# K and Q terms in four buffers, expert tables in four stages, the routing of the last two batches spread over 24 quarter tiles

## What was changed

**Buffers.** `HELD` becomes 4. The fourth pair Q3, K3 is new; Q2, K2 now share their memory with `w1_in1`, `w2_in1`, so the first load of W1 for tile 1 waits for S2 of batch 6. The split weights of even tiles go to Q0, K0 (W1) and Q3, K3 (W2), of odd tiles W1 to Q1, K1. In the table `FRONT` the offset of `k` goes from -8 to -11 (with its split and stack), that of `q` from -6 to -7.

**Table.** There are four stages: `SURE = (3, 2, 2)` tiles after groups 2, 3 and 4 in steps 68, 72 and 82, and the rest in step 93. `LIST_OPS = 80` is more than a stage has, so each stage runs in one go.

**Routing.** The steps end with 98, so 24 quarters (tiles 0 to 5) stand in them. What is left of batch 7's attention and the routing of groups 4 and 5 is set two or more quarters apart. SP's loads of tiles 2 to 6 and POOL's additions of tiles 0 to 3 get steps of their own. The second normalisation of batch 7 goes from DVE to POOL.

```diff
-    EARLY, NEXT = 3, 4
-    WHOLE = TOP * NT * P // TS - EARLY - NEXT
+    SURE = (3, 2, 2)
+    EARLY = sum(SURE)
+    WHOLE = TOP * NT * P // TS - EARLY
...
-    HELD = 3
+    HELD = 4
...
-    FRONT = dict(load=-16, ln1=-13, norm1=-11, residual=-10, k=-8, k_split=-7, k_stack=-7, xn=-8, xT=-7,
-                 q=-6, q_split=-5, q_stack=-5, mask_q=-3, v=-1, v_out=0, mrep=7, mx=8)
+    FRONT = dict(load=-16, ln1=-13, norm1=-11, residual=-10, k=-11, k_split=-10, k_stack=-10, xn=-8, xT=-7,
+                 q=-7, q_split=-6, q_stack=-6, mask_q=-3, v=-1, v_out=0, mrep=7, mx=8)
...
-        7: dict(div=75, divide=75, ao=76, aT=76, o=77, add=77, store=78, ln2=78, norm2=78, y=79, yT=79)}
+        7: dict(div=77, divide=77, ao=79, aT=79, o=81, add=81, store=83, ln2=81, norm2=82, y=84, yT=84)}
...
-        5: dict(logits=80, less_max=80, gate_exp=80, gates=81, compare=81, rank=81, tags=82, count=82, places=83,
-                rows=83, scatter=84)}
-    LISTED = {0: (2, 68), 1: (4, 78), 2: (5, 84)}
-    START, LAST = -16, 85
+        5: dict(logits=86, less_max=86, gate_exp=88, gates=88, compare=88, rank=89, tags=89, count=91, places=91,
+                rows=91, scatter=92)}
+    LISTED = {0: (2, 68), 1: (3, 72), 2: (4, 82), 3: (5, 93)}
+    START, LAST = -16, 98
...
-        SP_TILES = {69: (0, 1), 76: (2,), 79: (3,)}
+        SP_TILES = {69: (0, 1), 74: (2,), 77: (3,), 80: (4,), 85: (5,), 88: (6,)}
...
-        POOL_TILE = 82
+        POOL_TILES = {82: 0, 86: 1, 91: 2, 95: 3}
...
-                    if now["norm2"] < NB - 2:
+                    if now["norm2"] != NB - 2:
                         normalise(1, now["norm2"])
...
+        LIST_OPS = 80
...
-                if "total" in now and now["total"] < 2:
+                if "total" in now and s < UNIT_STEP:
                     for _ in lists_of(now["total"]):
                         pass
+                elif "total" in now:
+                    working = lists_of(now["total"])
...
                 if s >= UNIT_STEP:
+                    for _ in range(LIST_OPS):
+                        next(working, None)
                     dve_unit(s - UNIT_STEP)
```

More of the change, by code:

```diff
@@ L197, in build @@
         Bq = [sb(top, f"Bq{i}", [P, TT, L], BF16) for i in range(3)]
-        Q = [sb(top, f"Q{i}", [P, MP, L], F32R) for i in range(HELD)]
-        K = [sb(top, f"K{i}", [P, MP, L], F32R) for i in range(HELD)]
+        QK = [[sb(top, f"Q{i}", [P, MP, L], F32R), sb(top, f"K{i}", [P, MP, L], F32R)] for i in (0, 1, 3)]
+        with ExitStack() as held:
+            QK.insert(2, [sb(held, "Q2", [P, MP, L], F32R), sb(held, "K2", [P, MP, L], F32R)])
+        Q, K = zip(*QK)
+        w1_in, w2_in = [], []
+        for i in (1, 0):
+            w1_in.insert(0, sb(top, f"w1_in{i}", [P, KC, F])[:])
+            w2_in.insert(0, sb(top, f"w2_in{i}", [P, MF, E])[:])
         xT = sb(top, "xT", [P, KC, L])
@@ L343, in stage_of @@
         def stage_of(i):
-            return 1 if i < EARLY else 2 if i < EARLY + NEXT else 3
+            return 1 + sum(i >= sum(SURE[:k + 1]) for k in range(len(SURE)))
         def act_loads(s):
@@ L374, in sp_tile @@
                 sp.wait_ge(st_zero.sem, 16)
+            for k, n in ((1, 5), (2, 6)):
+                if i == sum(SURE[:k]):
+                    sp.wait_ge(st_list[n % KEPT].sem, 16 * TT * TOP * (n // KEPT + 1))
             if i == EARLY:
-                for n in range(5, 7):
-                    sp.wait_ge(st_list[n % KEPT].sem, 16 * TT * TOP * (n // KEPT + 1))
-            if i == EARLY + NEXT:
                 sp.wait_ge(st_list[7 % KEPT].sem, 2 * 16 * TT * TOP)
@@ L530, in pool_experts @@
         def pool_experts():
-            for i in range(1, NTILE):
+            for i in range(len(POOL_TILES), NTILE):
                 add_to_output(i)
@@ L664, in lists_of @@
             yield
-            if stage < 2:
-                n, start = ((EARLY, 0), (NEXT, EARLY))[stage]
+            if stage < len(SURE):
+                n, start = SURE[stage], sum(SURE[:stage])
                 yield from assign(n, start, TS, origins[0], avail[0])
@@ L714, in lists_of @@
             yield
-            yield from assign(WHOLE, EARLY + NEXT, TS, origins[0], avail[0])
-            done(dve.tensor_copy(table[:, 1, EARLY + NEXT:EARLY + NEXT + WHOLE], picked[:, 0:WHOLE]))
+            yield from assign(WHOLE, EARLY, TS, origins[0], avail[0])
+            done(dve.tensor_copy(table[:, 1, EARLY:EARLY + WHOLE], picked[:, 0:WHOLE]))
             yield
-            yield from assign(PARTS, EARLY + NEXT + WHOLE, P, origins[1], avail[1])
-            table_done.after(dve.tensor_copy(table[:, 1, EARLY + NEXT + WHOLE:], picked[:, 0:PARTS]))
+            yield from assign(PARTS, EARLY + WHOLE, P, origins[1], avail[1])
+            table_done.after(dve.tensor_copy(table[:, 1, EARLY + WHOLE:], picked[:, 0:PARTS]))
             yield
+        LIST_OPS = 80
         def w1_low(i, h):
@@ L784, in dve_unit, with dve_experts @@
                 scaled_sum(i - 1)
-        def dve_experts():
-            working = lists_of(2)
+        def dve_experts(working):
             for u in range(UNITS_IN_STEPS, 4 * NTILE):
-                for _ in range(8):
+                for _ in range(LIST_OPS):
                     next(working, None)
@@ L1016, in dve_attention @@
                 if s >= UNIT_STEP:
+                    for _ in range(LIST_OPS):
+                        next(working, None)
                     dve_unit(s - UNIT_STEP)
+            return working
         def w1_high(i, h):
```

41 lines of the change are left out of this document (21 added, 20 removed).

## The program it belongs to

```python
x = x + xattn(layernorm(x), ctx, ctx)          # q, k, v, 16 heads of 16, softmax, Wo, bo
def ffn(x):                                     # x: [2048, 256] after a second layernorm
    gate = softmax(flat_x @ w_gate.T)           # 8 experts
    topk_scores, topk_idx = top_k(gate, 2)
    cw = (one_hot(topk_idx, 8) * topk_scores[..., None]).sum(axis=1)
    h = gelu(einsum('td,edh->teh', flat_x, W1) + b1)
    y = einsum('teh,ehd->ted', h, W2) + b2
    return einsum('ted,te->td', y, cw)
x = x + ffn(layernorm(x))
```

## Where the time went without the edit

| | us |
|---|---|
| median of 3 runs | 562.02 (560.26 to 562.11) |
| the profiled execution, its own time | 559.71 |
| span in its profile (first to last instruction) | 557.4 |
| PE busy | 465.8 (84%) |
| DVE busy | 375.6 (67%) |
| ACT busy | 336.9 (60%) |
| POOL busy | 163.7 (29%) |

### Its profile

How to read it: one execution, slowest core, us unless ns; L and a number is a source line. 1 busy time by engine, 2 the same in 40 slices (tenths; PEclk the granted TensorE clock), 3 DMA queues, 4 the chain that set the end, 5 groups by cost and what they waited for, 6 DMA issues and landing times.

```text
span 557.4 us, 10523 instructions
## 1 busy us (share of the span) xinstructions
PE 465.8 (84%) x3741; PEld 397.6 (71%) x3741; DVE 375.6 (67%) x837; ACT 336.9 (60%) x571; POOL 163.7 (29%) x197
## 2 busy tenths in 40 slices
PE   5888888888988966674677699699999999999993
PEld 3455555555656643454577699699999999999993
DVE  3566564766667773656578499658887888878872
ACT  2124655655556524267375287568887888888880
POOL 5206030433320287240115025403332142222223
PEclk9997999999998987588797799989999999999997
DMA  6682424232312022293347168987788788788832
GB/s 212 202 221 99 148 71 136 90 135 75 107 64 75 22 98 81 82 354 118 95 143 221 38 184 252 220 282 224 240 239 253 220 266 280 233 255 274 251 55 28
DMA packets 68427, 92.57 MB, mean 166 GB/s; under 512 B 6901, under 2 KB 55189, under 8 KB 68373
## 3 DMA queue, kind: packets, MB, share of 16 engines
q1 hardware_dynamic: 59140, 80.92, 44.4%
q0 software_dynamic: 7152, 9.46, 8.8%
q10 hardware_dynamic: 2080, 1.49, 0.9%
HBM read 63.01 MB, written 14.26 MB: 139 GB/s over the span
## 4 chain that ended last, share of the span: by engine, by line
PE 55%; issue 16%; DVE 12%; ACT 7%; POOL 5%; DMA 2%; SPq 2%; ACTq 1%; another core or an unknown queue 0%; DVEq 0%; POOLq 0%
PE S L1208 17%; PE bank L1223 15%; PE bank L1268 6%; DVE nmax L855 5%; PE bank L1276 5%; PE S L1308 4%; POOL lists L567 3%; PE bank L1343 2%; PE S L1381 2%; ACT hf L1058 2%; PE S L1331 1%; ACT Q L1027 1%; PE bank L1190 1%; ACT W2p L1039 1%; PE bank L1260 1%
## 5 line engine op out<-in xcount | busy, mean ns | idle before, releaser
L1208 PE MATMUL S<-xgT,Q 128*128 128x256 f32 (+1 forms) x736 | 140.8, 292 | 3.7 <-issue 3.6
L526 POOL DMA_INDIRECT out<-y,slot x39 | 72.5, 1859 | 193.9 <-DVE y L772 128.6
L1208 PEld LDWEIGHTS S<-xgT,Q 128*128 128x128 f32 x736 | 119.5, 201 | 7.0 <-issue 6.8
L855 DVE TENSOR_REDUCE nmax<-S 128x4 f32<-128x1024 f32 x64 | 78.4, 1224 | 65.6 <-PE S L1308 60.1
L1208 PE MATMUL S<-xgT,K 128*128 128x256 f32 (+1 forms) x368 | 106.4, 289 | 2.7 <-issue 2.7
L1058 ACT ACTIVATE hf<-S,b1c 128x256 f32<-128x256 f32 (+1 forms) x184 | 70.5, 435 | 53.7 <-PE S L1208 51.4
L1133 ACT ACTIVATE prob<-S 128x1024 f32<-128x1024 f32 x64 | 65.5, 1024 | 44.1 <-PE S L1331 38.7
L758 DVE TENSOR_TENSOR hp<-hf,hp 128x512 fp32r<-128x512 f32 (+1 forms) x92 | 55.8, 608 | 36.6 <-ACT hp L1071 36.3
L1208 PEld LDWEIGHTS S<-xgT,K 128*128 128x128 f32 x368 | 73.8, 201 | 0.0
L725 DVE TENSOR_TENSOR K<-w_in,Q 128x1024 fp32r<-128x1024 f32 x46 | 56.3, 1225 | 21.6 <-ACT Q L1027 20.7
L1223 PE MATMUL bank<-W2p,hp 128*128 128x256 f32 x528 | 68.9, 287 | 1.4 <-DVE y L768 1.2
(11 more groups left out here) (182 smaller groups left out, 718.4 us busy)
## 6 DMA issues: line engine op xcount, KB each, us to landing
w_in<-in_W SPq DMA_DIRECT2D x46, 1024.0 KB
K<-flat_k SPq DMA_DIRECT2D x24, 256.0 KB, 2.5
Q<-flat_q SPq DMA_DIRECT2D x24, 256.0 KB
xg<-lists SPq DMA_DIRECT2D x16, 265.0 KB
b_in<-in_b SPq DMA_DIRECT2D x23, 128.0 KB, 6.5
lists<-zero SPq DMA_DIRECT2D x9, 265.0 KB
cin<-in_ctxT SPq DMA_DIRECT2D x8, 256.0 KB, 2.9
xin<-in_x SPq DMA_DIRECT2D x8, 256.0 KB, 3.4
```

Source lines behind the costliest of these rows:

```text
L526: st_y[i % 4].after(pool.indirect_dma_start(out=out, out_offset=bass.IndirectOffsetOnAxis(ap=slot[i % 4][:, t:t + 1], axis=0), in_=y[i % 2 ...
L855: max_done.after(dve.tensor_reduce(nmax[n % 4][:, :, :, m].rearrange("p t r -> p r t"), S1[:].rearrange("p r (t k) -> p r t k", t=TT), AX. ...
L1208: ins = pe.matmul(h_bank[pair][:, u, 0:n], W1p[k][a][:, kc, m * P:(m + 1) * P], xgT[k][c][:, kc, 0:n], start=(j == 0), stop=(j == len(term ...
```

## Expected

PE bounds the last stretch; PE or DVE's maximum the attention steps; ACT, then DVE the middle. Span 557.4 - 14.5 (attention) - 13.2 (middle) = 529.7, plus 2.3 outside the span: 532 us, range 522 to 547.

## Measured

Run time went down by 3.6%.

The changed kernel takes 542.5 us where the kernel before took 561.3 (medians of ten runs each); the ratio of the two is 0.9644, with a 95% interval from 0.9606 to 0.9682, which makes 541.3 of 561.3. The profiled execution took 539.73 us with a span of 538.1, against 559.71 and 557.4: 20.0 us less. The forecast was 532, 27.7 less, with a range of 522 to 547. So the sign and the range held, and 7.7 us of the forecast gain did not come. The rest of this document is about where they went.

What follows compares the result with a forecast made beforehand.

Steps and rivals of the forecast that it cites:

- Term 1: Attention periods: moving the K and Q products into other steps saves 14.5 us, counted as 13.5 and as 16.
- Term 2, first bullet: Middle, step 72: a 4.2 us table stage on DVE, about 2.8 in waits; first quarter at 249.5 instead of 248.13.
- Term 2, the waits of PE: Middle, quarters 1 to 8: waits for batch 7's division and batch 6's ranks, 3.5 us for both.
- Term 2, from quarter 9: Middle: DVE slowest, 36.4 us, then 10.5 of table; tile 4's W2 low half 13.2 us earlier than 344.04.
- POOL's queue: Batch 7's late store delays additions and scatter: counted as nothing; as rival 538 us, about 541 with DVE waiting, chance 0.10.
- The normalisation at nothing for DVE: Batch 7's second normalisation on POOL beside DVE's quarters: 0 for DVE, or up to 2.4 us by the shared-port rule.
- Term 3: Behind tile 4's W2 low half: tile 7's first quarter 30.4 us later, the jump costing nothing under SP's chain.
- the sign: One PE wait of 6 to 11 us for `scaled_sum(3)` ahead of the second last outputs.
- that cover: SP's chain ahead of tile 7 hides PE's jump; without it the jump would cost up to 6.3 us.
- The table in one go: Rival in the middle: the table on DVE eats the spreading, only the attention gain counts; 545 us, chance 0.13.
- The clock of the last stretch: Rival: short waits keep PE at the lower level, a tile costs 8 us more; 572 us at five tiles, chance 0.04.

Runs made afterwards that it cites:

- the terms alone: Kernel before with only four buffers and the moved K and Q products; 544.5 us, ratio 0.972.
- the three edits: Changed kernel with batch 7's store ahead of tile 4, zero blocks ahead of tile 6's W2, second table stage behind tile 0's rows; 529.2 us, 0.9443.
- the list in pieces: Changed kernel with the table's last stage cut into five pieces ahead of quarters 19 to 23; 546.2 us, ratio 0.9737.
- the store ahead: Changed kernel with SP issuing batch 7's store ahead of its loads for tile 4; 536.8 us, ratio 0.958.
- list sooner: The three edits plus the table's last stage one quarter sooner, ahead of quarter 18; 529.1 us, ratio 0.9432.

## Looking back

### Why the prediction was right or wrong

**Term 1, the attention: right in its steps, a little small.** From step 16 to 56 the five periods shrink from 121.1 to 104.4 us, 16.7, a little beyond the far end of what was forecast (14.5, counted as 13.5 and as 16); the kernel with the terms alone says 15.7. The pieces answer one by one: 3.4 us off the first three steps (3.3 forecast), 119.54 - 114.70 = 4.84 us for the sixth and seventh with K in them (5.0), 0.64 us of wait for `xT` (0.8).

**Ahead of it, not forecast and not the change's doing:** the first score product stands at 23.28 instead of 20.24, as the first product of Q took 3.75 us there, like the product of K ahead of it, where that of before took about 2. The kernel with the three edits has the same program there and took 1.96. In the experiments it stands anywhere from 20.5 to 23.6, and step 16 anywhere from 59.5 to 62.0 (60.6 before, 61.7 changed).

**Term 2, first bullet: wrong.** The first quarter was to start 1.4 us later, and came 4.5 later behind step 56. "About 2.8 of it lie in waits that DVE has there" is the step that failed: at that place only 1.50 us of the stage's 4.1 lay in a wait, the one which the second low half has when the stage is gone, and the rest delayed the rows. The longer waits stand behind the rows. Moved there, the stage cost nothing, 3.0 us less. The remaining 1.5 us, and 2.3 in the kernel with the terms alone, which has no such stage, lie between steps 61 and 68 (31.6 us in the changed kernel, 30.6 with the stage moved, 31.4 with the terms alone, 29.1 before). An output projection of the changed kernel took 3.62 us there and that of before 2.80 (the first row is the changed kernel's, the second that of before):

```profile
182.66 3.62 PE L1291 MATMUL bank<-WoT,aT 128*128 128x256 f32 x8
```

```profile
198.34 2.80 PE L1276 MATMUL bank<-WoT,aT 128*128 128x256 f32 x8
```

That is 0.8 us of it; in the other changed kernels the same projection took 2.82 to 3.62 us. The granted clock from step 61 to 68 was 0.57 in the changed kernel and 0.76 before, but the kernel with the list in pieces took 31.5 us there at 0.76. So the rest of what is lost there is not settled.

**Term 2, the waits of PE: right.** The division of batch 7 and the ranks of batch 6 were given 3.5 us together; PE waits 1.95 and 0.60.

**Term 2, from quarter 9, and the item "POOL's queue" at nothing: the step that lost most.** The forecast followed the store of batch 7 to SP and found room there. It did not follow the addition to DVE: `rows_low(4)` writes the slot buffer of tile 0. It also set the additions 3 us behind the store, and the first one starts 6.9 behind its issue. So the low half came at 88.2 us behind the first quarter where 81.3 were forecast; with the store ahead it is 83.1. The rival of POOL's queue, given 0.10 at 538 and, with a wait of DVE's, 541, is the one that came true. The profiled execution's 539.7 lies between, and the range held because it took this rival in. The 1.8 us that the stretch still lacks with the store ahead (83.1 for 81.3) go when the second stage of the table is moved as well (79.9 with the three edits).

**The normalisation at nothing for DVE: right.** What DVE lost beside POOL is small. Of the stage of the table that ran then, two operations are longer (0.39 instead of 0.17, 0.27 instead of 0.17), the rest are within 0.04 of what they are in step 72, and the whole stage takes 4.4 us instead of 4.1. What the prediction did not count is the other side of the move: on DVE the operation drags a wait for POOL along, 3.2 us in all.

```profile
270.39 2.43 POOL L565 TENSOR_SCALAR x2n<-x,mv,rstd 128x256 f32<-128x256 f32 x2
```

```profile
270.57 0.39 DVE L670 TENSOR_TENSOR avail<-full,taken 128x8 f32<-128x8 f32 x1
...
271.91 0.27 DVE L631 TENSOR_TENSOR inside<-pre,number 128x16 f32<-128x16 f32 x1
```

The Trainium skill's page "SBUF — State Buffer" (section "Who interferes with whom") has one of two such instructions wait out the other. Here DVE's small operations lost 0.3 us, not the 2.4 that the prediction worked out from it, and the measurement decides; with the store ahead, where DVE's large subtraction starts first, it is POOL's operation that is longer, 3.21 us instead of 2.43.

**Term 3: right, but for the size of one wait.** From the low half to the first quarter of tile 7 it is 30.3 us (30.4 forecast), the jump shows as 3.09 us of issue under SP's chain, the rows of tile 7 wait 2.15 behind it, and the last stretch is 182.6 for 183. PE's wait for DVE's sum ahead of the second last outputs is 5.76 us, where some 9 were forecast and 6 to 11 named as the sign. "Without that cover it would cost up to 6.3": 6.21 with the three edits.

**The other rivals.** The table in one go did not eat the spreading, and in pieces it is slower. The clock of the last stretch stayed at 0.98. So the sum was 7.7 us too good: 6.9 in the stretch to the low half (5.2 of it shown to be the store) and 3.1 at the first quarter, less 2.2 of attention more than forecast; the start up to step 16 took 1.0 more, the stretches behind the low half together 0.5 less, and the time around the span 0.7 less (1.6 instead of 2.3).

### What to carry to other kernels

When a store or an addition is put behind another item of a queue, follow it to its landing, and then to every engine that reuses a buffer which it frees: the engine that stood here was not the one that was looked at. A wait that an engine "has there" is cover only at its exact place in the program; a stage of work set a few instructions too early lost 3 us that lay free behind them. And a jump belongs beside a wait that would be there without it: in the changed kernel SP's chain hid both the 3.09 us and the quarters at the lower clock behind it.

### What was not expected of the hardware

PE's jump has no fixed price. It shows as 1.26 us of issue in the stretch where PE has always work queued, as 1.25 ahead of PE's wait for DVE's sum, as 3.09, 5.09 and 6.21 behind that wait (changed, list sooner, the three edits), and as two waits, 3.58 and 2.69, in the kernel before. The Trainium skill, "Runtime: NRT & Kernel Launch" (section "Instruction fetch mechanics"), says that a taken branch to a page that is not held must first fetch it by DMA; the trace agrees in so far as the time is one in which PE waits for nothing that the profile shows. In the 6.21 us one packet, 0.02 MB, is on the queue that the profile calls `q8 instruction`, but no row says for which engine it is or that PE waits for it.
